# Reciprocal root of two layer norms moved from GpSimd to Newton steps on VectorE

### Which function is being tuned?

```python
def _layernorm(x, axis=-1, eps=1e-05):
    m = jnp.mean(x, axis=axis, keepdims=True)
    v = jnp.var(x, axis=axis, keepdims=True)
    return (x - m) / jnp.sqrt(v + eps)

# x: 3125 nodes x 256, 50000 edges (src, dst, two kinds of type)
x = x + _L0_gnn_ref(_layernorm(x), ...)   # 8 relations, message = weight[etype] @ h[src], summed by dst, relu
x = x + _L0_ffn_ref(_layernorm(x), ...)   # norm 1: shared MLP + 4 experts, top 2 by a softmax gate
x = x + _L1_gnn_ref(_layernorm(x), ...)   # norm 2: gathered sums by dst into a GRU cell
x = x + _L1_ffn_ref(_layernorm(x), ...)   # GELU MLP, 8 experts, argmax
```

### Which lines change?

The root leaves GpSimd. VectorE computes it for both norms (128 x 2 values) in eleven instructions, all through `root_op`: a guess from the variance's bits in two steps (shift right, 0x5f3759df minus the result), and three Newton steps of three instructions each. They are placed among the additions and gate steps of the next turn; each waits for the one before by a semaphore. GpSimd's program keeps a single wait at the end of the sweep, for the last sums, and one small multiply.

```diff
+    m.half = sb("half", [P, 2])
+    m.past_ring = sb("past_ring", [P, 2])
...
     def gpsimd(g):
...
-                if p == 1 and (stages[2] or stages[5]):
-
-                    if isinstance(i, int) and i == NIT:
-                        g.wait_ge(s.summed, s.ring_free.reg)
-                    g.wait_ge(varied, has_var.reg)
-                    has_var.up()
-                    g.tensor_tensor(m.rstd[:, :], m.mv[:, :, 1], m.half_neg[:, :], ALU.pow).then_inc(rooted, 1)
...
-        turns(g, turn, 6, tail=1)
+        turns(g, turn, 0, tail=1)
+        g.wait_ge(s.summed, s.ring_free.reg)
+        g.tensor_tensor(m.past_ring[:, 0:1], m.half_neg[:, 0:1], m.half_neg[:, 0:1], ALU.mult)
...
     def vector(v):
...
+        var, near, half = m.mv[:, :, 1], m.rstd[:, :], m.half[:, :]
+        bits = near.bitcast(I32)
...
+            def root_op(op, *args, **named):
+
+                if norm_1 or norm_2:
+                    v.wait_ge(root_step, rs.reg)
+                    op(*args, **named).then_inc(root_step, 1)
+                    rs.up()
...
             window(0, 0, 1, 2, 3)
+            root_op(v.tensor_scalar, bits, var.bitcast(I32), 1, None, ALU.logical_shift_right)
             if more:
                 s.one_hots(v, i, 2)
+            root_op(v.tensor_scalar, bits, bits, -1.0, float(0x5f3759df), ALU.mult, ALU.add)
...
             window(1, 0)
+            root_op(v.scalar_tensor_tensor, out=half, in0=var, scalar=-0.5, in1=near, op0=ALU.mult, op1=ALU.mult)
             gate_step(v.tensor_reduce, m.gcol[:, 0:1], neg, AX.X, ALU.min)
             window(1, 1, 2)
+            root_op(v.tensor_tensor, half, half, near, ALU.mult)
...
             window(1, 3)
+            root_op(v.scalar_tensor_tensor, out=near, in0=half, scalar=1.5, in1=near, op0=ALU.add, op1=ALU.mult)
             gate_step(v.reciprocal, m.gcol[:, 2:3], m.gcol[:, 1:2])
             if more:
                 s.one_hots(v, i, 3)
+            root_op(v.scalar_tensor_tensor, out=half, in0=var, scalar=-0.5, in1=near, op0=ALU.mult, op1=ALU.mult)
...
+            root_op(v.tensor_tensor, half, half, near, ALU.mult)
             window(2, 0)
+            root_op(v.scalar_tensor_tensor, out=near, in0=half, scalar=1.5, in1=near, op0=ALU.add, op1=ALU.mult)
...
             window(2, 1)
+            root_op(v.scalar_tensor_tensor, out=half, in0=var, scalar=-0.5, in1=near, op0=ALU.mult, op1=ALU.mult)
...
             window(2, 2)
+            root_op(v.tensor_tensor, half, half, near, ALU.mult)
...
             window(2, 3)
+            root_op(v.scalar_tensor_tensor, out=near, in0=half, scalar=1.5, in1=near, op0=ALU.add, op1=ALU.mult)
...
             if norm_1 or norm_2:
-                v.wait_ge(rooted, root.reg)
-                root.up()
+                v.wait_ge(root_step, rs.reg)
+                rs.up()
...
-                v.tensor_scalar(m.mv[:, :, 1], m.mv[:, :, 1], EPS, None, ALU.add).then_inc(varied, 1)
+                v.tensor_scalar(m.mv[:, :, 1], m.mv[:, :, 1], EPS, None, ALU.add).then_inc(root_step, 1)
```

More of the change, by code:

```diff
@@ L754, in sem @@
         return ctx.enter_context(nc.semaphore("f_" + name))
-    (loaded, setup, copied, agg_half, x_agg, x_mix, st_step, varied, rooted, norm1, norm2, turned1, turned2, in_tT, in_hT, logit_task,
+    (loaded, setup, copied, agg_half, x_agg, x_mix, st_step, root_step, norm1, norm2, turned1, turned2, in_tT, in_hT, logit_task,
      l1_task, a1_done, l2_task, a2_done, g_step, exped, wt_task, wt_done, spread, weighted, l3_task,
      keyed, whn_in, gh_task, gh_out) = (
-        sem(s) for s in ("loaded", "setup", "copied", "agg_half", "x_agg", "x_mix", "st_step", "varied", "rooted", "norm1", "norm2",
+        sem(s) for s in ("loaded", "setup", "copied", "agg_half", "x_agg", "x_mix", "st_step", "root_step", "norm1", "norm2",
                          "turned1", "turned2", "in_tT", "in_hT", "logit_task", "l1_task", "a1_done", "l2_task",
@@ L820, in gpsimd @@
         s.walk_gather(g)
-        has_var = Level(g, "f_has_var", 1)
         def turn(i, stages):
@@ L1065, in vector @@
     def vector(v):
-        (root, n1free, n2free, st, lg, gs, e1, e2, wtfree, spr, a2in, ag, l3, xa_done, xm_done, sl) = (Level(v, "f_v" + n, k) for n, k in (
+        (rs, n1free, n2free, st, lg, gs, e1, e2, wtfree, spr, a2in, ag, l3, xa_done, xm_done, sl) = (Level(v, "f_v" + n, k) for n, k in (
             ("root", 1), ("n1free", 1), ("n2free", 1), ("st", 16), ("lg", 1), ("gs", 0), ("e1", 1), ("e2", 2),
```

### What did one profiled run look like?

How to read it: one execution, slowest core, us unless ns; L and a number is a source line. 1 busy time by engine, 2 the same in 40 slices (tenths; PEclk the granted TensorE clock), 3 DMA queues, 4 the chain that set the end, 5 groups by cost and what they waited for, 6 DMA issues and landing times.

```text
span 1412.6 us, 27212 instructions
## 1 busy us (share of the span) xinstructions
PE 1220.7 (86%) x8404; PEld 1063.7 (75%) x8404; DVE 570.3 (40%) x2008; ACT 359.2 (25%) x979; POOL 886.6 (63%) x935
## 2 busy tenths in 40 slices
PE   4367788888988898878888999999999999669996
PEld 4245677767776777757788999999999999558886
DVE  6334455555445555341233344443443443332221
ACT  8001222222223222350012222222222223302221
POOL 2677777777777776017767777777777770014442
PEclk9567899999899999985678999999999999859999
DMA  8421122222222222133333444444444442475552
GB/s 253 124 53 51 50 56 66 65 56 63 64 56 65 65 57 58 35 116 97 106 86 110 137 135 131 142 128 136 145 123 138 145 124 74 136 263 183 182 187 91
DMA packets 94027, 153.64 MB, mean 109 GB/s; under 512 B 33377, under 2 KB 64556, under 8 KB 93840
## 3 DMA queue, kind: packets, MB, share of 16 engines
q0 software_dynamic: 37504, 102.29, 25.0%
q1 hardware_dynamic: 56464, 50.61, 11.3%
HBM read 123.66 MB, written 28.77 MB: 108 GB/s over the span
## 4 chain that ended last, share of the span: by engine, by line
PE 42%; POOL 24%; issue 14%; DMA 9%; DVE 5%; ACT 1%; DVEq 1%; POOLq 0%; ACTq 0%; SPq 0%
POOL work L517 12%; POOL region L517 11%; PE ps L1741 8%; DMA region<-h_table,src_now 5%; PE ps L856 4%; PE ps L1351 3%; PE ps L551 3%; DMA work<-g_table,src_now 3%; PE ps L1354 3%; PE ps L544 2%; PE ps L930 2%; PE ps L1727 2%; PE ps L873 2%; PE ps L1375 2%; PE ps L1296 2%
## 5 line engine op out<-in xcount | busy, mean ns | idle before, releaser
L517 POOL DMA_INDIRECT region<-h_table,src_now x392 | 392.9, 1002 | 122.9 <-issue 122.9
L517 POOL DMA_INDIRECT work<-g_table,src_now x392 | 384.6, 981 | 119.1 <-issue 112.9
L551 PE MATMUL ps<-region 128*128 128x48 f32 x1568 | 223.4, 291 | 28.6 <-DMA region<-h_table,src_now 27.0
L544 PE MATMUL ps<-work 128*128 128x128 f32 x784 | 156.0, 322 | 102.4 <-DMA work<-g_table,src_now 75.7
L551 PEld LDWEIGHTS ps<-region 128*128 128x128 f32 x1568 | 208.9, 208 | 41.2 <-DMA region<-h_table,src_now 32.3
L544 PEld LDWEIGHTS ps<-work 128*128 128x128 f32 x784 | 114.4, 206 | 142.8 <-DMA work<-g_table,src_now 93.8
L647 DVE TENSOR_TENSOR region<-region,ps 128x128 f32 x392 | 112.8, 288 | 220.5 <-PE ps L544 155.8
L856 PE MATMUL ps<-work 128*128 128x256 f32 x400 | 115.1, 439 | 2.5 <-ACT work L994 2.5
L1741 PE MATMUL ps<-region,work 128*128 x512 | 116.5, 381 | 0.0
L653 DVE TENSOR_TENSOR region<-region,ps 128x96 f32 x98 | 24.9, 255 | 203.8 <-PE ps L556 198.3
L1741 PEld LDWEIGHTS ps<-region,work 128*128 128x128 f32 x512 | 95.6, 192 | 11.9
(11 more groups left out here) (237 smaller groups left out, 1707.4 us busy)
## 6 DMA issues: line engine op xcount, KB each, us to landing
rows<-work SPq DMA_DIRECT2D x25, 512.0 KB
region<-in_Wd SPq DMA_DIRECT2D x8, 1024.0 KB, 11.8
work<-g_table,src_now POOLq DMA_INDIRECT x392, 2.5
region<-h_table,src_now POOLq DMA_INDIRECT x392, 2.8
work<-in_xT SPq DMA_DIRECT2D x5, 640.0 KB, 9.2
h_table<-work SPq DMA_DIRECT2D x25, 128.0 KB, 1.8
gh_table<-edges SPq DMA_DIRECT2D x25, 128.0 KB, 2.2
region<-gh_table SPq DMA_DIRECT2D x25, 128.0 KB
```

The source lines that it names most:

```text
L517: g.indirect_dma_start(self.ring[:, j, :], None, self.table, bass.IndirectOffsetOnAxis(ap=self.m.src_now[:, j:j + 1], axis=0)).then_inc(se ...
L544: mm = pe.matmul(m.ps[:, k % 2, (j % SG) * P:(j % SG + 1) * P], self.ring[:, j, :], m.hot0[:, j % (2 * SG), :], start=True, stop=True)
L551: pe.matmul(m.ps[:, k % 2, c * GWIN:(c + 1) * GWIN], self.ring[:, j, c * P:(c + 1) * P], m.hot1[:, j, :], start=(j % SG == 0), stop=(j % S ...
```

### How fast was the old version?

| what | value |
|---|---|
| time, median of 3 | 1411.05 us (1409.24 to 1413.41) |
| profiled execution | 1415.01 us, span 1412.6 us |
| TensorE matmul busy | 1220.7 us (86%) |
| GpSimd busy | 886.6 us (63%) |
| VectorE busy | 570.3 us (40%) |
| first sweep's gathers, L517 from `g_table` | 392, 384.6 us, mean 981 ns |
| root, L837 | 28, median 734 ns, from 115.8 to 623.6 us of the span |

### What did the forecast say?

The prediction took GpSimd's row of gathers to bound the kernel where the change acts. 15.8 us gained less 1.2 us given back made 14.6 us, so 1411 - 15 = 1396 us, range 1387 to 1407.

### What happened to the run time?

Run time went down by 1.2%.

The kernel after takes 1396.05 us (median of 4, 1389.86 to 1399.32) against 1412.23 us before (median of 4, 1409.24 to 1414.46): a ratio of 0.9882, 95% interval 0.9853 to 0.991, or 13 to 21 us less. The profiled execution has a span of 1393.0 us, 19.6 us less than the one before.

The account below looks back on a forecast made before the run.

Parts of the forecast that it names:

- the sum: Whole kernel: 15.8 us gained in the first sweep's row less 1.2 us in the drain, net 14.6 us less.
- The root's price: GpSimd's row of gathers, first sweep: the reciprocal root costs 0.75 us a turn, 15.8 us for 21 turns, all on the path.
- VectorE's 11 steps are hidden while the sweep runs: First sweep: about 2.2 us a turn on VectorE, busy less than half the time and waiting for TensorE, expected not to show.
- 1.2 us come back in the drain: Behind the sweep's last turn: the last block's 11 steps run exposed, 2.2 us instead of about 1 us.
- The way to a slower kernel: First sweep: two more compares meet gathers each turn, 15.5 us, plus 3 us exposed steps: about 1415 us; chance of slower 0.04.

### Why was the prediction right, and where it missed?

The main cause is GpSimd's row of gathers. In the first sweep 392 indirect gathers follow one another, mostly every 1.25 us, and the rest of the turn follows them; the root stood among them in 21 turns. Taking it out made the row, from the first to the last gather's start, 517.5 - 502.0 = 15.5 us shorter, of the 16 us between the medians (1412.23 to 1396.05 us). With a root of the same shape put back in 22 turns, read by nobody, and VectorE's steps kept, the row took 521.7 us and the kernel 1418.45 us: the gain was gone. TensorE's clock is no rival: its mean in the row was 0.89 before and 0.91 after, but at 0.89 the row without a root, with GpSimd's loop unrolled as before, took 500.1 us.

The forecast was 1396 us, made up of 15.8 us gained in the row and 1.2 us given back at its end. That it met the median to a tenth of a us is in part luck: single executions after lie between 1389.86 and 1399.32 us, and the sum left out a stretch that moved by 2.2 us.

- The root's price, 0.75 us a turn and 15.8 us for 21 turns, was right: 15.5 us. It is made up as the prediction had it: the instruction's 0.74 us and a longer gather behind it (1.04 instead of 0.94 us), less a shorter gap (0.18 instead of 0.30 us). With an unread product of 0.2 us in 22 turns the row was 506.9 us long, 14.8 us less than with the unread root, which differed only in the operation. So it is the root's length that the row paid for.
- That VectorE's 11 steps are hidden while the sweep runs was right. With the steps left out altogether the row took 504.4 us against 502.0 us with them, and the kernel 1399.33 us: nothing came back that stands out of the scatter.
- That 1.2 us come back in the drain was right in size: the last block's way from variance to norm 2 grew from 1.16 to 2.37 us. What it was measured from missed, though. The prediction counted about 1 us for the old root; the trace shows that the store of the block ahead ended that wait, about 0.1 us after the root, and with no root at all it was 1.15 us. The steps had to outlast the store before they showed.
- The sum stopped at 14.6 us. The profiled execution is 19.6 us shorter. That step missed: the prediction left out two stretches: from the last norm 2 to the second sweep's first gather (6.05 us before, 3.87 us after), and the second sweep itself (782.1 and 779.2 us). The second moved between 779.2 and 783.6 us in seven kernels with the same code there, so its 2.9 us are no part of the change. The first was 3.9 us in all six kernels without a root that is waited for; neither holding GpSimd back until the last norm 2 (3.87 us) nor unrolling its loop as before (3.91 us) brought the 6 us back. In the trace of before, instruction packets of 8 and 16 KB arrive in GpSimd's last 2.6 us ahead of that gather, which fits a wait for code; in the other six kernels they come with the gather. Its cause stays open, and with one trace of before chance isn't excluded.
- The way to a slower kernel, two more compares of VectorE meeting a gather in each turn for 15.5 us, was sized far too high. 60 gathers started during a compare after the change and 47 before, 13 more and not 42, many of them near the compare's end. The 392 gathers took 384.6 us before and 383.8 us after, and between 381.8 and 388.1 us in all seven kernels: 6 us from end to end. A gather is held back only if it starts while the compare runs (1.44 us at 304.68), not if it is already under way (0.94 us at 310.18).

On that last point the Trainium skill, page "SBUF — State Buffer", section "Who interferes with whom", says that a VectorE instruction with two inputs in SBUF contends with a GpSimd instruction that reads SBUF, and that the order of issue decides which of the two blocks. The trace agrees for the gather: 1.44 us where the compare was first, 0.94 us where the gather was. It shows no compare held back by a gather: the one that started at 310.89 us, with the gather still under way, took 0.68 us, and the compares that started while no gather ran took 0.69 us on average.

One thing the runs leave loose: the kernel with the unread roots was 0.43% (6 us) slower than the kernel before, not equal to it. In its profiled execution the row is 4.2 us longer than before (one root more, 0.75 us, and 3.5 us in longer gathers) and the drain 5.7 us, of which VectorE's last steps are 1.2 us, with TensorE's clock at a mean of 0.94 there instead of 1.00, that is part of the time at 1.2 GHz instead of 2.4 GHz. Why the clock and the meetings differ from kernel to kernel was not tried.

### What carries over to other kernels?

Where an engine's queue of DMA starts sets the pace, look at every other instruction on that engine, however small its share of the page: here 21 instructions of mostly 0.74 us were paid for by about their length, 15.5 us or 1.1% of the kernel. Move them to an engine that waits for the pacing one, even if it needs eleven instructions for one, and spread them so that only the last block's chain is exposed. A short instruction is not free either: a product of 0.2 us cost as little as 0.08 us where no compare held anything back, as part of it lies in the gap between two gathers, but 22 of them made the row 4.9 us longer, 0.22 us each.

### What did the runs show of the hardware?

- On GpSimd an element-wise instruction on 128 x 2 values took 0.73 us as a power and 0.21 us as a product, in the same place, where no compare of VectorE held it back.
- A gather's start on GpSimd leaves a gap of 0.30 us to the next one; an element-wise instruction between them has 0.02 us ahead of it and 0.15 to 0.19 us behind it.
- A gather that starts with 0.15 to 0.66 us of VectorE's compare (0.68 us) still to run takes that rest plus 0.82 us: 0.81 to 0.82 us in all 47 such meetings of the kernel after. With less of the compare left it takes 0.94 to 0.96 us, as it does alone.
- The drain between the sweeps, where TensorE leads the chain, took 68.1 us before and 69.2 us after at a mean clock of 1.00, and 73.8 us at 0.94 with the unread roots, with nearly the same work.
